# Filler banks ahead of block sums on VectorE, and filler skipped by a build-time account

## The chip, the cores and the metric

The kernel runs on one Trainium2 chip, the same program on its 8 cores, each with 2048 of the 16384 tokens and with no exchange between the cores. The metric is the device time in microseconds of the slowest core.

## What is computed

One transformer layer with pre-normalization on X of 2 x 8192 x 1024: an attention of which only the diagonal of the softmax is used, and a top-1 mixture of 8 experts.

```python
Q = (Q * scale).reshape(n, heads, l, d)           # heads 16, l 8192, d 64
...
scores = jnp.einsum('neax,nebx->neab', Q, K)
A = jax.nn.softmax(scores, axis=2)
diag = jnp.diagonal(A, axis1=2, axis2=3)
out = diag[..., None] * V
...
logits = xf @ Wr.T + br
expert_idx = jnp.argmax(logits, axis=-1)
h = jax.nn.relu(jnp.einsum('td,efd->etf', xf, W1) + b1[:, None, :])
y = jnp.einsum('etf,edf->etd', h, W2) + b2[:, None, :]
```

The reshape cuts the 8192 tokens in 16 heads of 512 tokens, each token standing for 16 rows of 64 values. So a head's scores are 8192 x 8192 products of depth 64, exponentiated and summed over the queries' side; beyond the sum only the diagonal is wanted.

## The kernel before, in words

A core takes its 2048 tokens in NR = 4 windows w of 512, a head each. A window has 64 rows r (4 tiles of 128 tokens times 16 groups `gb` of 64 columns, the keys), and each row has 16 score blocks of 128 x 512, one for each group `ga` of the queries: a matmul of 64 x 128 by 64 x 512 (L516).

**The slots.** TensorE writes score blocks three at a time (now and then four) into one half of PSUM, banks 0 to 2 or 4 to 6; such a step is a slot, numbered n, 1280 of them in all, 320 a window, 5 a row. ScalarE takes the exponential of the slot's blocks with one instruction and sums them on the way (L661 and L665). TensorE may write slot n only when ScalarE has finished n - 2 (`aE`). Row sums go to ZC.

**The block of VectorE.** From row PLAIN[w] on (18, 2, 2, 2) the 16th block of a row isn't given to ScalarE: after slot 0 of the row TensorE puts it into bank 3 (VBANK, L528), and VectorE evaluates a polynomial in place of the exponential and sums it, `power_sums`, three passes over 128 x 512 (L733, L736, L737). There are 232 such blocks. TensorE waits for `vX` before it writes the next one.

**The filler.** All other products of the stage are filler between the slots: transposes of the next window's input (`xlt`), the projections Q, K, V (`proj`, eight products of 128 x 512 each, L324), K with its halves swapped (`swap_k`, L337), the diagonal of the scores (`diag`: sums over the 64 columns of each group in f32, L347, and of the squares in bf16, L352), and for every tile of 128 tokens the `tail`: normalization of the diagonal, heads, output projection, layer norm, router. Every filler group ends in one PSUM bank and counts `pM`; VectorE takes the bank out and counts `vM`. During the slots the ring of filler banks is ONE_BANK, bank 7 alone, so TensorE can start a group only when VectorE has taken out the last one (`bank()` of TensorE, L277 to L283).

Filler is written as Python generators that yield a cost per product. A loop after each slot (L534 to L549) takes from them while `spare` is above zero:

```python
spare = min(spare + SPARE[size], SPARE[size] + 1.0)
begun = False
while spare > 0 and r >= hold:
    cost = next(fill, 0)
    if cost is None:
        if begun:
            break
```

A group that opens yields None first (`breath`), a pause yields 0 and ends the slot's filler, and a negative cost holds filler back until a row.

**VectorE's order** is written in Python too, and must take the banks in the order in which TensorE fills them. `ends()` (L285) notes for each bank how many blocks TensorE had issued when the group ended, in VBEFORE. `bank()` of VectorE (L745) first runs `power_sums_to(VBEFORE[kM])`, the sums of all these blocks, then waits for the bank. So the sums of a block stand ahead of the first bank that ends after it, whatever the distance.

**The experts.** When the four windows are done, tokens are gathered by expert and go through the two layers (L573 to L613 on TensorE, weights streamed by SP's queue). POOL's queue converts the weights to bf16 during the first half of the score stage.

Of the kernel before, what the change touches and what calls it, by code (L numbers as in the profile page):

```python
# [54 lines left out]

SPARE = {3: 1.5, 4: 2.5}

# [29 lines left out]
PLAIN = (18, 2, 2, 2)  # L87
VBANK = 3
ALL_BANKS = (7, 6, 5, 4, 3, 2, 1, 0)
ONE_BANK = (7,)  # L90
# [11 lines left out]
def build_nc():  # L102
# [26 lines left out]
    with ExitStack() as st:  # L129
# [119 lines left out]
        MARK = {}  # L249
        VBEFORE = []  # L250

# [22 lines left out]
        def _(e):  # L274
            ring, base, kM, nX = ALL_BANKS, 0, 0, 0

            def bank():  # L277
# [6 lines left out]

            def ends():  # L285

                VBEFORE.append(nX)

# [14 lines left out]
            def xlt(w, tc):  # L303
                yield from breath()
                b = bank()
                e.wait_ge(vXN, 4 * w + tc + 1)
                for c in range(DC):
                    mm = e.transpose(bf(b)[:, c * P:(c + 1) * P],
                                     XN[:, tc % 2, c * P:(c + 1) * P], IDB[:])
                    if c % 2 == 1 and c < DC - 1:  # L310
                        yield 1
                mm.then_inc(pM, 1)
                ends()
                MARK["xlt", w, tc] = kM
                yield 1

            def proj(w, g, mc):
                yield from breath()
                if w == 0 and mc == 0:
                    e.wait_ge(sW[g], 16)  # L320
                b = bank()
                e.wait_ge(vM, MARK["xlt", w, 3])
                for kc in range(DC):
                    mm = e.matmul(PS[:, b, :], WR[:, g, kc, mc * P:(mc + 1) * P], XLT[:, kc, :],  # L324
                                  start=(kc == 0), stop=(kc == DC - 1))
                    if kc < DC - 1:
                        yield 1
                mm.then_inc(pM, 1)
                ends()
                MARK["qkv"[g], w, mc] = kM  # L330
                yield 1

            def swap_k(w, c):
                yield from breath()
                b = bank()
                e.wait_ge(vM, MARK["k", w, c])
                e.matmul(PS[:, b, :], SWAP[:], KB[w % 2][:, c, :], start=True, stop=True).then_inc(pM, 1)  # L337
                ends()
                MARK["s", w, c] = kM
                yield 1  # L340

            def diag(w, c):
                yield from breath()
                b = bank()
                e.wait_ge(vPR, DC * w + c + 1)
                for t0 in range(4):
                    e.matmul(PS[:, b, 2 * t0:2 * t0 + 2],  # L347
                             PROD[:, c % 2, t0 * P:(t0 + 1) * P], GM2[:],
                             start=True, stop=True)
                yield 2  # L350
                for i in range(8):
                    mm = e.matmul(PS[:, b, 8 + 2 * i:10 + 2 * i],  # L352
                                  SQ[:, i // 4, i % 4 * P:(i % 4 + 1) * P], GM2B[:],
                                  start=True, stop=True)
                mm.then_inc(pM, 1)
                ends()
                MARK["d", w, c] = kM
                yield 2

            def bound(w):  # L360
# [4 lines left out]
                if w == 0:  # L365
                    e.wait_ge(sINB, N_INB)
                e.matmul(PS[:, b, 0:2 * P], ONEF[:], PROD[:, 0, 0:2 * P],
                         start=True, stop=True).then_inc(pM, 1)
                ends()
                MARK["b", w] = kM  # L370
# [27 lines left out]
            def router_sums():  # L398
# [7 lines left out]
                mm.then_inc(pM, 1)  # L406
                ends()
                yield 1

            def tail(w, t, pw, q):  # L410
# [4 lines left out]
                e.transpose(bf(b)[0:NG, 0:P], DGT[:], IDB[:]).then_inc(pM, 1)  # L415
                ends()
                rows = kM
                yield 1
                yield from pieces(pw, q, 0)
                for h in range(2):  # L420
# [7 lines left out]
                    mm.then_inc(pM, 1)  # L428
                    ends()
                    yield 1  # L430
# [4 lines left out]
                for hh in range(2):  # L435
# [9 lines left out]
                    mm.then_inc(pM, 1)  # L445
                    ends()
                    yield 1
                MARK["x1", w, t] = kM
                yield from pause(2)
                for hh in range(2):  # L450
# [9 lines left out]
                    mm.then_inc(pM, 1)  # L460
                    ends()
                    yield 2
# [4 lines left out]
                for c in range(DC):  # L467
                    mm = e.matmul(PS[:, b, 0:8], X1T[:, c, :], WRT[:, c, :],
                                  start=(c == 0), stop=(c == DC - 1))
                    if c < DC - 1:  # L470
                        yield 1
                mm.then_inc(pM, 1)
                ends()
                MARK["lg", w, t] = kM
# [7 lines left out]
                         start=True, stop=True).then_inc(pM, 1)  # L482
                ends()
                yield 1
# [6 lines left out]
            new_ring(ONE_BANK)  # L491
            n = 0
            for w in range(NR):
# [7 lines left out]
                for r in range(64):  # L501
# [6 lines left out]
                    for slot, size in enumerate(slots(w, r)):  # L508
# [14 lines left out]
                        if slot == 0 and r >= PLAIN[w]:  # L523
# [8 lines left out]
                            ga += 1  # L532
                            nX += 1
                        spare = min(spare + SPARE[size], SPARE[size] + 1.0)  # L534
                        begun = False
                        while spare > 0 and r >= hold:
                            cost = next(fill, 0)
                            if cost is None:
                                if begun:
                                    break  # L540
# [4 lines left out]
                            else:  # L545
                                spare -= cost
                                begun = True
# [174 lines left out]
        def _(e):  # L722
# [22 lines left out]
            def bank():  # L745

                nonlocal kM
                power_sums_to(VBEFORE[kM])
                kM += 1
                e.wait_ge(pM, kM)  # L750
                return ring[(kM - 1 - base) % len(ring)]
# [585 lines left out]
```

## Time and profile before

| | us |
|---|---|
| median of 3 runs | 2652.31 |
| lowest and highest | 2650.03, 2695.1 |
| the profiled execution, its own time | 2648.58 |
| its span, first to last instruction (core 2, the slowest) | 2646.8 |
| spans of the eight cores | 2637.2 to 2646.8 |
| mean granted TensorE clock of the cores | 0.743 to 0.756 |

Rows of a timeline give start us, duration us, engine, line, operation, out<-in, the number merged, and in brackets how long the engine was idle ahead of it and whom it waited for. PE is TensorE, DVE VectorE, ACT ScalarE. In rows of stretches each engine has its busy us with the number of instructions in brackets, in the order PE, PEld (weight loads), DVE, ACT, POOL, then the granted clock as a share of 2.4 GHz, the DMA share and GB/s. Products are pipelined on TensorE and their ends are modelled, so the starts are what to read; a row "x3" merges three.

### The profile page before, as it was taken

To read this page: it belongs to the slowest core of one execution; us is meant where nothing else is said; L and a number is where in the kernel's file an instruction comes from. 1 tells how busy PE (TensorE), PEld (TensorE's weight loads), DVE (VectorE), ACT (ScalarE), POOL (GpSimd) and SP (SyncE) were. 2 spreads that over 40 slices of the span, in tenths; PEclk is the share of its full clock that TensorE was granted. 3 is DMA by queue.
4 is the path that set the end of the run, shared out by engine and by line. 5 is a ranking of instruction groups with operands and counts; after the bars stand their busy time and mean duration, and the time that the engine had idled before them with its cause. 6 is when DMAs were issued, how large, how long until landed. Compare 5 with 4: busy or idle time off the path is not lost. (4 is left out here: it accounts for less than half of the span.)

```text
span 2646.8 us, 26601 instructions; the slowest of 8 cores (2637.2 to 2646.8 us)
## 1 busy us (share of the span) xinstructions
PE 2140.6 (81%) x10039; PEld 731.9 (28%) x10160; DVE 1011.1 (38%) x2502; ACT 1955.6 (74%) x2709; POOL 150.3 (6%) x202
## 2 busy tenths in 40 slices
PE   5877777777877877787778787887877599999998
PEld 2221111221111212211112121110111256666665
DVE  4224444445443444444434444443434312221221
ACT  2998999889999988999999889999999411111111
POOL 0000000000000000000010000000000101111101
PEclk9776686768686757676767667665555599999999
DMA  9999999999999999999930000012000269998995
GB/s 199 130 110 110 120 122 120 126 121 119 118 123 123 121 122 118 121 118 119 121 45 20 1 20 6 15 52 90 12 1 12 66 235 302 300 312 274 304 294 140
DMA packets 38860, 329.61 MB, mean 125 GB/s; under 512 B 8712, under 2 KB 9544, under 8 KB 26432
## 3 DMA queue, kind: packets, MB, share of 16 engines
q0 software_dynamic: 16000, 156.41, 50.1%
q1 hardware_dynamic: 22000, 171.30, 19.4%
q8 instruction: 83, 1.36, 0.2%
q14 instruction: 57, 0.47, 0.1%
q10 hardware_dynamic: 720, 0.08, 0.0%
HBM read 449.05 MB, written 157.63 MB: 229 GB/s over the span
## 5 line engine op out<-in xcount | busy, mean ns | idle before, releaser
L516 PE MATMUL PS<-AR 64*128 64x512 bf16 x3864 | 1103.9, 527 | 338.1 <-ACT EB L665 152.7
L665 ACT ACTIVATE EA<-PS 128x1536 bf16<-128x1536 f32 x580 | 870.6, 1501 | 77.3 <-PE PS L516 76.6
L665 ACT ACTIVATE EB<-PS 128x1536 bf16<-128x1536 f32 x580 | 870.2, 1500 | 59.2 <-PE PS L516 58.5
L516 PEld LDWEIGHTS PS<-AR 64*128 64x128 bf16 x3864 | 156.0, 101 | 992.3 <-ACT EB L665 407.7
L713 ACT ACTIVATE AR<-PS,PROD 128x320 bf16<-128x320 f32 x128 | 67.5, 527 | 453.8 <-PE PS L613 453.8
L733 DVE TENSOR_SCALAR_CACHE_REDUCE YV<-PS 128x512 f32<-128x512 f32 x232 | 160.4, 691 | 590.5 <-PE PS L528 586.8
L324 PE MATMUL PS<-XLT,WR 128*128 128x512 bf16 x710 | 291.3, 482 | 37.9 <-DVE VB L858 11.4
L590 PE MATMUL PS<-WR,AR 128*128 128x512 bf16 (+1 forms) x1223 | 226.3, 380 | 7.7 <-issue 7.1
L613 PE MATMUL PS<-AR,WR 128*128 128x0 bf16 x1600 | 179.0, 275 | 0.5 <-DVE AR L1010 0.5
L736 DVE SCALAR_TENSOR_TENSOR YV<-YV 128x512 f32<-128x512 f32 x232 | 160.6, 692 | 8.1
L737 DVE SCALAR_TENSOR_TENSOR YV<-YV 128x512 f32<-128x512 f32 x232 | 160.5, 692 | 7.9
L613 PEld LDWEIGHTS PS<-AR,WR 128*128 128x128 bf16 x1600 | 157.2, 99 | 22.0 <-issue 2.1
L324 PEld LDWEIGHTS PS<-XLT,WR 128*128 128x128 bf16 x768 | 62.5, 105 | 314.8 <-issue 249.5
L665 ACT ACTIVATION_READ_ACCUMULATOR EA<-PS 128x1 f32 x580 | 148.1, 255 | 0.0
L665 ACT ACTIVATION_READ_ACCUMULATOR EB<-PS 128x1 f32 x580 | 148.0, 255 | 0.0
L1043 DVE TENSOR_SCALAR AR<-PS,PROD 128x320 bf16<-128x320 f32 x128 | 70.5, 551 | 192.5 <-PE PS L613 192.5
L590 PEld LDWEIGHTS PS<-WR,AR 128*128 128x128 bf16 (+1 forms) x1248 | 101.5, 102 | 125.8 <-issue 11.1
L528 PE MATMUL PS<-AR 64*128 64x512 bf16 x232 | 124.7, 538 | 0.0
L661 ACT ACTIVATE EA<-PS,NEGD 128x1536 bf16<-128x1536 f32 (+1 forms) x60 | 103.6, 1727 | 2.5 <-PE PS L516 2.4
L661 ACT ACTIVATE EB<-PS,NEGD 128x1536 bf16<-128x1536 f32 x60 | 93.5, 1559 | 4.7 <-PE PS L516 4.5
L441 PE MATMUL PS<-WR,SA 128*128 128x512 bf16 x240 | 90.2, 441 | 8.3 <-issue 5.4
L1010 DVE COPY AR<-PS 128x1024 bf16<-128x1024 bf16 (+1 forms) x24 | 14.4, 602 | 198.3 <-PE PS L573 198.3
(134 smaller groups left out, 1312.9 us busy)
## 6 DMA issues: line engine op xcount, KB each, us to landing
w1b<-w1t POOLq DMA_DIRECT2D x64, 1024.0 KB, 19.6
w2b<-w2t POOLq DMA_DIRECT2D x64, 1024.0 KB, 19.5
WR<-w2b SPq DMA_DIRECT2D x26, 2048.0 KB, 12.3
WR<-w1b SPq DMA_DIRECT2D x25, 2048.0 KB, 12.6
XA<-w1b SPq DMA_DIRECT2D x7, 2048.0 KB, 11.7
XA<-w2b SPq DMA_DIRECT2D x6, 2048.0 KB, 15.4
XA<-x SPq DMA_DIRECT2D x16, 512.0 KB, 52.9
XR<-x SPq DMA_DIRECT2D x16, 512.0 KB, 57.5
```

Of the source, the lines that this page charges most:

```text
L324: mm = e.matmul(PS[:, b, :], WR[:, g, kc, mc * P:(mc + 1) * P], XLT[:, kc, :], start=(kc == 0), stop=(kc == DC - 1))
L441: mm = e.matmul(PS[:, b, :], SA[:, kc, :], WR[:, 3, kc, hh * 512:(hh + 1) * 512], start=(kc == 0), stop=(kc == DC - 1))
L516: mm = e.matmul(PS[:, (n % 2) * 4 + i, :], kb[w % 2][hp:hp + 64, gb // 2, t0 * P:(t0 + 1) * P], QB[w % 2][hp:hp + 64, ga // 2, :], start=T ...
L528: e.matmul(PS[:, VBANK, :], kb[w % 2][hp:hp + 64, gb // 2, t0 * P:(t0 + 1) * P], QB[w % 2][hp:hp + 64, ga // 2, :], start=True, stop=True, ...
L590: mm = e.matmul(PS[lo:lo + n, YB[ch][h % len(YB[ch])], :], HB[:, j, t0:t0 + n], w2[:, jj, h * 512:(h + 1) * 512], start=(j == 0), stop=(j ...
L613: mm = e.matmul(sums, w1[:, kc, (k % 8) * P:(k % 8 + 1) * P], toks, start=(kc == 0), stop=(kc == DC - 1))
L661: e.activation(EO[n % 2][:, 0:size * 512], scores, AF.Exp, bias=NEGD[:, w % 2, t0, gb:gb + 1], accum_out=ZC[:, w % 2, r, i:i + 1]).then_in ...
L665: e.activation(EO[n % 2][:, 0:size * 512], scores, AF.Exp, accum_out=ZC[:, w % 2, r, i:i + 1]).then_inc(aE, 1)
L733: e.tensor_scalar(YV[:], PS[:, VBANK, :], 1.0, 0.0, ALU.mult, ALU.add, accum_out=ZY[:, w % 2, r:r + 1]).then_inc(vX, 1)
L736: step(e.scalar_tensor_tensor(YV[:], YV[:], PA, YV[:], ALU.add, ALU.mult))
L737: e.scalar_tensor_tensor(YV[:], YV[:], PE4, YV[:], ALU.add, ALU.mult, accum_out=ZT[:, w % 2, r:r + 1]).then_inc(vS, 1)
L1043: e.tensor_scalar(HB[:, k, :], PS[:, MID + m % NMID, 0:COLS], B1C[:, ei * NF + k:ei * NF + k + 1], 0.0, ALU.add, ALU.max).then_inc(vCH, 1)
```

## The change

**VectorE.** TensorE now notes in VSLOTS the slot count at which each block was issued, and `ends` notes in GROUPS for every bank the slot count n and the number of blocks. VectorE's `bank()` runs, ahead of bank kM, the sums of all blocks that had been issued when the bank before it ended, and of those issued since only the ones at least LEAD = 2 slots before this bank's end. A block issued in the last slot or the one before it stands behind the bank. Over the whole program the next bank ends less than 2 slots behind a block for 83 of the 232 blocks in the old order of filler and for 86 in the new one.

**TensorE.** `ends(takes, then)` also keeps an account at build time of when VectorE will be free, in microseconds: 1.42 a slot, 2.2 for the sums of a block, `takes` for a bank (0.2 to 0.75), `then` for work behind it (0 to 2.2). At the opening of a group (None) the loop ends the slot's filler not only if filler has begun in this slot, but also if the account has the bank free later than 0.3 us past the slot. That second test alone ends the filler of 9 slots.

**SPARE.** The filler allowed behind a slot of three blocks is 1.65 instead of 1.5. The sum of filler costs in the 1280 slots is 1417 before and 1416 now. By the units in a slot:

| units in a slot | 0 | 1 | 2 | 3 | 4 |
|---|---|---|---|---|---|
| slots before | 408 | 462 | 295 | 95 | 20 |
| slots after | 491 | 292 | 376 | 112 | 9 |

```diff
-SPARE = {3: 1.5, 4: 2.5}
+SPARE = {3: 1.65, 4: 2.5}
...
+SLOT_US, SUMS_US, LEAD = 1.42, 2.2, 2
...
-        VBEFORE = []
+        GROUPS, VSLOTS = [], []
...
+            n, vector_free, bank_free, waiting = 0, 0.0, 0.0, []
...
-            def ends():
-
-                VBEFORE.append(nX)
+            def ends(takes, then=0.0):
+
+                nonlocal vector_free, bank_free
+                GROUPS.append((n, nX))
+                for at in waiting:
+                    if n - at >= LEAD:
+                        vector_free = max(vector_free, at * SLOT_US) + SUMS_US
+                bank_free = max(vector_free, n * SLOT_US) + takes
+                vector_free = bank_free + then
+                for at in waiting:
+                    if n - at < LEAD:
+                        vector_free += SUMS_US
+                waiting.clear()
...
-                ends()
+                ends(0.75, 0.7 if g == 1 else 0.0)
...
-                ends()
+                ends(0.4, 1.4)
...
                             nX += 1
+                            VSLOTS.append(n)
+                            waiting.append(n)
...
                             if cost is None:
-                                if begun:
+                                if begun or bank_free > n * SLOT_US + 0.3:
                                     break
...
             def bank():
 
                 nonlocal kM
-                power_sums_to(VBEFORE[kM])
+                end, _ = GROUPS[kM]
+                if kM > 0:
+                    power_sums_to(GROUPS[kM - 1][1])
+                power_sums_to(sum(1 for at in VSLOTS[:GROUPS[kM][1]] if end - at >= LEAD))
                 kM += 1
```

The other calls of `ends` get costs in the same way, and a line that set n to 0 is gone.

VectorE in the second window before, at the start of a tile's tail (the stretch of 958 to 975 us of the profile). YV rows are the sums of a block, WRS is the copy of the normalized rows' bank, AR written from PS with BKS is a key bank, PROD the product that follows it, AR by CAST the swapped key bank, NEGD the first read of the diagonal's bank:

```order
L733 TENSOR_SCALAR YV,ZY<-PS 128x512
L736 SCALAR_TENSOR_TENSOR YV<-YV 128x512
L737 SCALAR_TENSOR_TENSOR YV,ZT<-YV 128x512
L901 COPY WRS<-PS 16x128
L733 TENSOR_SCALAR YV,ZY<-PS 128x512
L736 SCALAR_TENSOR_TENSOR YV<-YV 128x512
L737 SCALAR_TENSOR_TENSOR YV,ZT<-YV 128x512
L844 TENSOR_SCALAR AR<-PS,BKS 128x512
L847 TENSOR_TENSOR PROD<-AR 128x512
L807 CAST AR<-PS 128x512
L809 TENSOR_SCALAR NEGD<-PS 128x4x2
```

The same place in the changed kernel:

```order
L921 COPY WRS<-PS 16x128
L750 TENSOR_SCALAR YV,ZY<-PS 128x512
L753 SCALAR_TENSOR_TENSOR YV<-YV 128x512
L754 SCALAR_TENSOR_TENSOR YV,ZT<-YV 128x512
L864 TENSOR_SCALAR AR<-PS,BKS 128x512
L867 TENSOR_TENSOR PROD<-AR 128x512
L827 CAST AR<-PS 128x512
L750 TENSOR_SCALAR YV,ZY<-PS 128x512
L753 SCALAR_TENSOR_TENSOR YV<-YV 128x512
L754 SCALAR_TENSOR_TENSOR YV,ZT<-YV 128x512
L829 TENSOR_SCALAR NEGD<-PS 128x4x2
```

The first group of sums has moved behind WRS. The second stands behind the key bank, because that group ends ahead of the block in the new order of filler, and behind the swap bank, which ends in the block's own slot. It now stands ahead of the diagonal's bank.

TensorE at the same place before, from the small transpose (IDB) that ends the group of WRS. PS<-AR x3 is a slot, PS<-XLT,WR are filler products of a key projection:

```order
L415 MATMUL PS<-IDB,DGT 16x128
L516 MATMUL PS<-AR 128x512 x3
L324 MATMUL PS<-XLT,WR 128x512 x3
L516 MATMUL PS<-AR 128x512 x3
L324 MATMUL PS<-XLT,WR 128x512
L516 MATMUL PS<-AR 128x512 x3
L324 MATMUL PS<-XLT,WR 128x512 x2
L516 MATMUL PS<-AR 128x512 x3
L324 MATMUL PS<-XLT,WR 128x512
L516 MATMUL PS<-AR 128x512 x3
L528 MATMUL PS<-AR 128x512
L324 MATMUL PS<-XLT,WR 128x512
```

And in the changed kernel:

```order
L431 MATMUL PS<-IDB,DGT 16x128
L531 MATMUL PS<-AR 128x512 x3
L340 MATMUL PS<-XLT,WR 128x512 x3
L531 MATMUL PS<-AR 128x512 x3
L340 MATMUL PS<-XLT,WR 128x512 x2
L531 MATMUL PS<-AR 128x512 x3
L340 MATMUL PS<-XLT,WR 128x512
L531 MATMUL PS<-AR 128x512 x3
L340 MATMUL PS<-XLT,WR 128x512 x2
L531 MATMUL PS<-AR 128x512 x3
L543 MATMUL PS<-AR 128x512
```

The eight products of the group stand behind four slots instead of five, and the group ends ahead of the next block instead of behind it.

## Rows read from the trace of the kernel before

**Rows 1.** The page: busy shares, and the span in 40 slices.
```profile
PE 2140.6 (81%) x10039; PEld 731.9 (28%) x10160; DVE 1011.1 (38%) x2502; ACT 1955.6 (74%) x2709; POOL 150.3 (6%) x202
...
ACT  2998999889999988999999889999999411111111
...
PEclk9776686768686757676767667665555599999999
```

**Rows 2.** Stretches: busy us and instructions of each engine, TensorE clock, DMA.
```profile
52.00:2078.00 2026.00, 1586.86 (x6115) 377.77 (x6191) 863.18 (x2205) 1882.35 (x2575) 83.18 (x143) 0.67 0.66 85
217.00:1700.00 1483.00, 1160.68 (x4577) 286.41 (x4638) 666.88 (x1700) 1355.54 (x1863) 68.53 (x124) 0.70 0.77 94
1700.00:2078.00 378.00, 293.73 (x988) 55.56 (x990) 151.88 (x400) 370.50 (x516) 6.76 (x4) 0.55 0.09 31
```

**Rows 3.** Timeline 958 to 967 us, all engines, one filler bank behind sums.
```profile
958.06 0.63 PE L528 MATMUL PS<-AR 64*128 64x512 bf16 x1
...
958.62 0.27 PE L415 MATMUL PS<-IDB,DGT 128*16 128x128 bf16 x1
...
958.84 1.54 ACT L665 ACTIVATE EB<-PS 128x1536 bf16<-128x1536 f32 x1
958.85 0.69 DVE L733 TENSOR_SCALAR_CACHE_REDUCE YV<-PS 128x512 f32<-128x512 f32 x1 [3.94 <-PE PS L528]
...
960.26 1.55 ACT L665 ACTIVATE EA<-PS 128x1536 bf16<-128x1536 f32 x1
...
960.93 0.21 DVE L901 COPY WRS<-PS 16x128 bf16<-16x128 bf16 x1
...
961.60 1.06 PE L324 MATMUL PS<-XLT,WR 128*128 128x512 bf16 x2 [1.47 <-DVE WRS L901]
...
962.59 1.03 PE L516 MATMUL PS<-AR 64*128 64x512 bf16 x3
...
963.66 1.45 ACT L665 ACTIVATE EB<-PS 128x1536 bf16<-128x1536 f32 x1 [1.75 <-PE PS L516]
...
964.10 1.03 PE L516 MATMUL PS<-AR 64*128 64x512 bf16 x3
...
966.03 1.03 PE L516 MATMUL PS<-AR 64*128 64x512 bf16 x3
...
967.10 1.45 ACT L665 ACTIVATE EB<-PS 128x1536 bf16<-128x1536 f32 x1 [0.39 <-PE PS L516]
```

**Rows 4.** Waits: who for whom, us in total, times, longest us.
```profile
DVE YV L733 <- PE PS L528: 586.8, 172, 7.6
...
ACT EA L665 <- PE PS L516: 76.6, 102, 2.6
...
ACT EB L665 <- PE PS L516: 58.5, 66, 3.2
...
PE PS L347 <- DVE AR L807: 24.8, 18, 2.3
```

**Rows 5.** Timeline of ScalarE: first and last of the 63 idle pieces.
```profile
224.94 1.45 ACT L665 ACTIVATE EA<-PS 128x1536 bf16<-128x1536 f32 x1 [1.38 <-PE PS L516]
...
1693.10 1.45 ACT L665 ACTIVATE EA<-PS 128x1536 bf16<-128x1536 f32 x1 [0.91 <-PE PS L516]
```

**Rows 6.** Timeline: the diagonal's sums at the upper clock, then at the lower.
```profile
429.94 1.05 PE L347 MATMUL PS<-GM,PROD 128*128 128x2 f32 x8 [1.92 <-DVE AR L807]
...
567.94 1.87 PE L347 MATMUL PS<-GM,PROD 128*128 128x2 f32 x8
...
570.81 1.45 ACT L665 ACTIVATE EB<-PS 128x1536 bf16<-128x1536 f32 x1 [1.02 <-PE PS L516]
```

**Rows 7.** Timeline 1042 to 1050 us: the swap bank behind sums, then a diagonal.
```profile
1042.35 0.60 PE L516 MATMUL PS<-AR 64*128 64x512 bf16 x3 [0.51 <-ACT EB L665]
...
1046.09 1.87 PE L347 MATMUL PS<-GM,PROD 128*128 128x2 f32 x8 [1.70 <-DVE AR L807]
...
1049.17 1.45 ACT L665 ACTIVATE EB<-PS 128x1536 bf16<-128x1536 f32 x1 [2.58 <-PE PS L516]
```

More of the change, by code:

```diff
@@ L312, in xlt @@
                 mm.then_inc(pM, 1)
-                ends()
+                ends(0.7)
                 MARK["xlt", w, tc] = kM
@@ L337, in swap_k @@
                 e.matmul(PS[:, b, :], SWAP[:], KB[w % 2][:, c, :], start=True, stop=True).then_inc(pM, 1)
-                ends()
+                ends(0.7)
                 MARK["s", w, c] = kM
@@ L355, in diag @@
                 mm.then_inc(pM, 1)
-                ends()
+                ends(0.4, 1.4)
                 MARK["d", w, c] = kM
@@ L368, in bound @@
                          start=True, stop=True).then_inc(pM, 1)
-                ends()
+                ends(0.3, 0.6)
                 MARK["b", w] = kM
@@ L406, in router_sums @@
                 mm.then_inc(pM, 1)
-                ends()
+                ends(0.2)
                 yield 1
@@ L415, in tail @@
                 e.transpose(bf(b)[0:NG, 0:P], DGT[:], IDB[:]).then_inc(pM, 1)
-                ends()
+                ends(0.2)
                 rows = kM
@@ L428, in tail @@
                     mm.then_inc(pM, 1)
-                    ends()
+                    ends(0.7)
                     yield 1
@@ L445, in tail @@
                     mm.then_inc(pM, 1)
-                    ends()
+                    ends(0.7, 0.7)
                     yield 1
@@ L460, in tail @@
                     mm.then_inc(pM, 1)
-                    ends()
+                    ends(0.7, 2.2 if hh == 1 else 0.0)
                     yield 2
@@ L472, in tail @@
                 mm.then_inc(pM, 1)
-                ends()
+                ends(0.5, 1.8)
                 MARK["lg", w, t] = kM
@@ L482, in tail @@
                          start=True, stop=True).then_inc(pM, 1)
-                ends()
+                ends(0.4, 1.0)
                 yield 1
@@ L491, in _ @@
             new_ring(ONE_BANK)
-            n = 0
             for w in range(NR):
```

## The prediction

> **What bounds the kernel now.** I read the page first: the busy shares and the forty slices [rows 1]. TensorE (PE) is busy 81% of the span, but ScalarE (ACT) and TensorE change places in it. Up to the 32nd slice ScalarE stands at 8 or 9 tenths while the granted TensorE clock wanders between 0.5 and 0.8; after it ScalarE falls to 1 tenth and TensorE is full at a clock of 0.9. So there are two stages: scores with their exponentials, then the experts. The change touches only code ahead of the experts.
>
> The stretches come next [rows 2]. From 52 to 2078 us, the 2026.0 us of the score stage, ScalarE works 1882.35 us and is idle 143.7. TensorE works 1586.86 us at a mean clock of 0.67, VectorE (DVE) only 863.18. ScalarE's own work can't shrink: where nothing holds it, one exponential starts 1.42 us after the other (958.84 and 960.26 in [rows 3]). So 143.7 us are all that a reordering can win here, and the question is what ends each piece of that idle. By the waits it is TensorE's scores of L516: 76.6 + 58.5 us in 168 waits [rows 4].
>
> A wait for TensorE doesn't say what TensorE waited for. I went along the timeline and put each idle piece of ScalarE over 0.08 us into one of two cases. In the first, TensorE had itself waited over 0.3 us for VectorE just ahead of the late scores. [Rows 3] show one. At 958.06 TensorE issues the score block that VectorE sums (L528), at 958.62 the small transpose that ends a filler group (L415). VectorE first does the block's three sums, from 958.85 to 960.9; only then comes WRS, the copy of 0.21 us that frees TensorE's one filler bank. TensorE stands 1.47 us at its next filler (961.60) and ScalarE starves for 1.75 us (963.66). In the second case TensorE waited for nobody and was too slow: at the lower clock, where three scores take 1.03 us, a step with two filler products takes 1.93 us (964.10 to 966.03), and one with a single product 1.51 (962.59 to 964.10).
>
> The count: 63 idle pieces, 87.7 us in sum, follow a wait for VectorE in which sums stood ahead of a bank that ended in their block's own slot or the next; [rows 5] show the first and the last. Another 112 pieces, 48 us, are of the second case. The last few us are waits without sums ahead.
>
> **The change part by part.**
>
> *VectorE's order.* In the orders of the two kernels 83 of 232 blocks have a bank that ends within LEAD of them before, 86 after, and those banks are now taken first. The copy at WRS could start at about 958.9 instead of 960.93, long before TensorE asks. Gross gain of this term: 87.7 us, with bounds of 0 and 87.7.
>
> What stays of it: the diagonal's sums in f32 (L347) are slow by themselves. At 567.94 no wait for VectorE precedes them, they take 1.87 us at the lower clock, and ScalarE is idle for 1.02 us after them [rows 6]. At 1046.09 a wait of 1.70 us and the same 1.87 us lead to one idle piece of 2.58 us [rows 7]. About 12 of the 63 pieces hold such a diagonal at the lower clock: 12 x 1.0 = +12 us.
>
> What comes new: the sums are not gone, they stand ahead of the bank behind. If that group is eight products it costs nothing, since it lasts four or five slots of 1.42 us against 2.1 us of sums. It costs where two short groups follow a block, which the new order has about five times in each of three windows and less in the fourth. Counted from the block's start, by [rows 3]: the first bank's matmuls end at 0.9, it is copied by 1.1 to 1.6, the sums end 2.1 later and the second bank's copy up to 0.7 after them, so at 3.5 to 4.4. TensorE asks for the bank at 3.4 (two slots on, plus 0.6). So these stalls are of 0 to 1.0 us where both groups end within a slot of the block; where they end in slots one and two, all but the sums moves a slot on and it is the same. With slack used up by a slow clock I take the upper end, 16 x 0.95 = +15 us, bounds 0 and 30. The swap bank ahead of a diagonal [rows 7] isn't among them: the diagonal ends two slots on.
>
> Queued behind the wait that is moved ahead are the sums, and for them TensorE's next block (five slots on) and the next filler. VectorE was idle for 3.94 us ahead of the sums at 958.85 [rows 3], so it has slack to wait in. The Trainium skill (TensorE: Matmul & The Clock Gate, section "Architectural detail: the array is 16× 32×32, not 1× 128×128") says that VectorE's queue is strictly first in, first out. That speaks against the change: sums can't slip past a bank that is late, and at its worst this is the first rival.
>
> *TensorE's account.* The test `bank_free > n * SLOT_US + 0.3` holds filler back in 9 of 1280 slots. At most that spares nine stalls of 1.5 us, at worst it takes filler from nine slots that is made up by slots of two at 0.5 us: -13 to +5 us. I take 0, the nearer row being the 0.5.
>
> *SPARE 1.65 for 1.5.* The filler's sum stays (1417 units), but it is packed denser: 376 slots with two units instead of 295, 292 with one instead of 462, 112 with three instead of 95, 9 with four instead of 20. At the lower clock a slot with one costs 1.51 - 1.42 = 0.09 us over ScalarE's step, with two 0.51, and each further product 0.42 more, so 0.93 and 1.35. That is 81 x 0.51 - 170 x 0.09 + 17 x 0.93 - 11 x 1.35 = 27 us, if every slot ran at the lower clock and the two score buffers took nothing up. The same prices make the filler of before cost 462 x 0.09 + 295 x 0.51 + 95 x 0.93 + 20 x 1.35 = 307 us, of which 48 were found. So I scale by 48/307: +4 us, bounds 0 and +27.
>
> *Behind a stall.* Of those 48 us, 19.8 (46 pieces) lie within 9 us after a stall on VectorE, as the 0.39 at 967.10 [rows 3]: both buffers had just run dry. Without the stall some are taken up: -8 us, bounds 0 and -20.
>
> *What is late next.* ScalarE's own 1882 us. The experts (from 2102 us) start when the stage ends and cost what they cost. The last filler of a window stands five slots earlier than before, so no rest is left for a window's end.
>
> **Sum.** -87.7 + 12 + 15 + 0 + 4 - 8 = -64.7 us against the profiled execution, 2648.6 us by its own time (span 2646.8 and 1.8 around it): 2584. The median of the runs shown is 2652.3, 3.7 us above that execution, which sits near the lowest of the three (2650.0); I forecast 2586, 2.5% under the median.
>
> **Rivals.**
>
> *The stall comes back a bank later.* Sums stand in order, and the deferred ones meet the tails' short groups (row transposes, two of heads, two of X1T, the counts). For it: VectorE's waits for blocks, 586.8 us in 172 [rows 4], show that it stands at the head of its queue most of the time, so each wait in the wrong place counts. Against: most groups are eight products. With half of the 87.7 left: -44 + 12 + 8 = -24, 2625 us.
>
> *The clock follows.* Three scores at 1042.35 take 0.60 us, the upper level of 2.4 GHz; after TensorE stood 1.70 us, the diagonal at 1046.09 takes 1.87 us against 1.05 at the upper level [rows 6, 7], so it went to 1.2 GHz around a stall. If stalls hold the clock down, most of the slow-TensorE idle and the diagonals' 12 us go as well: -87.7 + 15 - 35 = -108, 2541 us at the far end and 2560 in the middle. Against: in the last stretch the clock is 0.55 with ScalarE busy 370.50 of 378 us [rows 2], so it also falls where filler is thin. The Trainium skill says in the same page, section "A second HAM failure mode: psum-queue depth-cycling", that small idles between groups of matmuls make the clock swing; by that rule the time would be this rival's.
>
> *Slower: TensorE becomes the bound.* Most stalls only hid that TensorE is behind at 1.2 GHz, so the reorder wins 10 us, and the denser filler costs its whole 27. The place is the runs of eight-product groups, keys and values. It decides once the clock of 217 to 1700 us, now 0.70 [rows 2], falls towards 0.55. 2648.6 - 10 + 27 = 2666 us. Against: TensorE stood 1.47 us at 961.60 with nothing to do [rows 3].
>
> *The change doesn't do what it says.* The account's slots of 1.42 us hold only while ScalarE never idles, and it skips in 9 slots alone. Then nearly all of the gain is the reorder's, and the time is the forecast's.
>
> **How the numbers follow.** The forecast's case (2568 to 2604) 0.52, the stall that returns 0.25, the clock 0.17, slower than before 0.06. Four fifths of the forecast's case lie under 2599, which is 2% under the median, and all of the clock's case: 0.42 + 0.17 = 0.59 for faster by over 2% (about what a measurement of this kernel can tell from no change); 0.02 over 2705; the rest within. The range holds the forecast's case, the clock's from its middle and most of the stall's: 2550 to 2630.
>
> **What would show it.** Right: ScalarE's waits for L516 fall from 135 us to 60 to 80; TensorE's 24.8 us at L347 for VectorE [rows 4] fall under 8; nobody waits over 1 us for WRS; the clock of 217 to 1700 us stays within 0.05 of 0.70. Wrong: many waits of about 1 us at the second group behind a block; idle of ScalarE without a wait of TensorE grown from 48 us beyond 70; a clock near 0.8.

## The result, and the profile after

The changed kernel takes 2588.89 us (median of 4 runs, 2588.46 to 2589.30) against 2655.06 for the kernel before (4 runs). The ratio is 0.9757, with a 95% interval of 0.9738 to 0.9776: 2.4% faster. The forecast was 2586. Now and then an execution of any of these kernels shows one die at a lower clock and takes some per cent longer (one of the four before took 2695.1 us); the medians here count such executions, the ratios leave them out.

The page first, with its busy shares, ScalarE's slices and the granted clock, beside [rows 1]:

```profile
PE 2096.4 (81%) x10046; PEld 724.6 (28%) x10160; DVE 1008.5 (39%) x2502; ACT 1946.1 (75%) x2709; POOL 149.2 (6%) x202
...
ACT  2999999999999998999998989999999211111110
...
PEclk9787686768677766776685758656555699999999
```

ScalarE's slices of the score stage are mostly 9 now, where 8 and 9 took turns. Next the stretches, cut where the stage ends now, with the columns of [rows 2]:

```profile
52.00:2017.00 1965.00, 1543.87 (x6124) 371.21 (x6192) 861.71 (x2210) 1875.49 (x2578) 82.12 (x143) 0.69 0.69 88
217.00:1640.00 1423.00, 1132.75 (x4565) 279.88 (x4622) 662.97 (x1696) 1349.11 (x1865) 67.91 (x124) 0.71 0.81 99
1640.00:2017.00 377.00, 283.39 (x964) 53.87 (x966) 150.37 (x402) 367.18 (x513) 6.75 (x4) 0.56 0.09 29
```

The two cuts don't lie alike: the last exponential ends at 2080.33 us before, past the cut at 2078, and at 2015.20 now, ahead of the cut at 2017. With each stage taken to that end, it lasts 1963 us instead of 2028, which is 65.1 less. ScalarE works 1875.49 us in it, before 1884.75, and is idle 87.7, before 143.6. So 55.8 us of the gain are idle and 9.3 are ScalarE's own busy time, which the prediction had as a thing that can't shrink. Why that fell is open; it doesn't go with the number of idle pieces, which is 180 in e2 and 144 in e1, at 1877.8 and 1877.3 us of busy time. The clock of the middle stretch went from 0.70 to 0.71.

The last exponential of the stage, before and then changed:

```profile
2078.69 1.64 ACT L665 ACTIVATE EB<-PS 128x1536 bf16<-128x1536 f32 x1
```

```profile
2013.56 1.64 ACT L682 ACTIVATE EB<-PS 128x1536 bf16<-128x1536 f32 x1
```

It starts 65.1 us earlier, and the span is 60.2 us shorter. So some 5 us were given back behind it, 568.1 us to the span's end before and 573.0 now; TensorE's wait for the gathered tokens (DMA into AR from xt2d) makes 2.8 of them, 12.8 us before and 15.6 now:

```profile
PE PS L590 <- DMA AR<-xt2d,PAD: 15.6, 2, 15.1
```

The waits of the changed kernel, as in [rows 4] (L682 is L665 before, L531 is L516, L363 is L347, L750 is L733):

```profile
DVE YV L750 <- PE PS L543: 354.8, 118, 5.0
...
ACT EB L682 <- PE PS L531: 48.8, 84, 3.2
...
ACT EA L682 <- PE PS L531: 30.6, 68, 1.0
...
PE PS L363 <- DVE AR L827: 15.1, 12, 2.5
```

ScalarE waits 79.4 us for the scores, before 135.1. VectorE's idle ahead of the sums fell from 586.8 to 354.8 us: much of it now stands ahead of the bank that it takes first (ahead of WRS 65.4 us instead of 15.1, for one).

With the idle pieces of ScalarE sorted as in the prediction (over 0.08 us; "VectorE" where TensorE had just waited for it over 0.3 us), here counted over the timelines of the kernels that the argument uses:

| kernel | all pieces, us | behind VectorE | TensorE alone | own-slot banks behind sums | sums between key and swap |
|---|---|---|---|---|---|
| before | 178, 142.0 | 66, 94.0 | 112, 48.0 | 62 | 0 |
| changed | 164, 86.7 | 9, 17.1 | 155, 69.6 | 0 | 6 |
| e1 order alone | 144, 101.8 | 25, 47.1 | 119, 54.6 | 0 | 9 |
| e2 SPARE alone | 180, 123.2 | 45, 63.9 | 135, 59.3 | 53 | 0 |
| e3 no account | 164, 95.8 | 16, 27.8 | 148, 68.1 | 0 | 6 |
| e4 SPARE 1.5 | 147, 108.9 | 31, 56.6 | 116, 52.2 | 0 | 15 |
| e5 pairs | 144, 66.2 | 2, 2.6 | 142, 63.5 | 0 | 0 |
| e8 SPARE 1.8 | 133, 80.3 | 17, 28.2 | 116, 52.1 | 0 | 9 |
| e10 pairs, 1.8 | 121, 59.7 | 9, 6.9 | 112, 52.7 | 0 | 0 |

The last two columns are counted in the kernels' orders, not in time: banks that end in their block's own slot with its sums ahead of them, and places where deferred sums stand between a key's bank and the swap's bank one slot later.

The place of [rows 3] in the changed kernel, on the timeline:

```profile
924.41 0.63 PE L543 MATMUL PS<-AR 64*128 64x512 bf16 x1
...
924.97 0.27 PE L431 MATMUL PS<-IDB,DGT 128*16 128x128 bf16 x1
...
925.28 0.21 DVE L921 COPY WRS<-PS 16x128 bf16<-16x128 bf16 x1 [4.02 <-PE PS L431]
925.42 0.67 DVE L750 TENSOR_SCALAR_CACHE_REDUCE YV<-PS 128x512 f32<-128x512 f32 x1
...
926.80 1.06 PE L340 MATMUL PS<-XLT,WR 128*128 128x512 bf16 x2 [0.33 <-issue]
...
928.87 1.45 ACT L682 ACTIVATE EB<-PS 128x1536 bf16<-128x1536 f32 x1 [0.62 <-PE PS L531]
```

The copy WRS stands 0.3 us behind the transpose that ends its group and the sums follow it. TensorE's next filler starts in its turn at 926.80, without a wait for VectorE. ScalarE still idles 0.62 us at 928.87: at the lower clock the step with two filler products is too long, the second case of the prediction, and this time nobody waited.

A place of the other kind stayed. The block at 504.53, the key's bank, the swap product and the diagonal:

```profile
504.30 0.60 PE L531 MATMUL PS<-AR 64*128 64x512 bf16 x3 [0.51 <-ACT EA L682]
...
504.53 0.38 PE L543 MATMUL PS<-AR 64*128 64x512 bf16 x1
...
505.48 0.75 DVE L864 TENSOR_SCALAR AR<-PS,BKS 128x512 bf16<-128x512 f32 x1 [4.79 <-PE PS L340]
...
506.29 0.39 PE L353 MATMUL PS<-AR,SWAP 128*128 128x512 bf16 x1
...
506.88 0.68 DVE L750 TENSOR_SCALAR_CACHE_REDUCE YV<-PS 128x512 f32<-128x512 f32 x1
...
508.94 0.68 DVE L827 CAST AR<-PS 128x512 bf16<-128x512 f32 x1
...
509.68 1.87 PE L363 MATMUL PS<-GM,PROD 128*128 128x2 f32 x8 [1.92 <-DVE AR L827]
...
511.48 1.03 PE L531 MATMUL PS<-AR 64*128 64x512 bf16 x3
...
512.55 1.45 ACT L682 ACTIVATE EB<-PS 128x1536 bf16<-128x1536 f32 x1 [2.59 <-PE PS L531]
```

The key's bank passed the sums (505.48). The swap's product ended at 506.7, a slot behind the key's group, and the sums stand ahead of its bank, so the copy comes at 508.94. TensorE stands 1.92 us ahead of the diagonal and ScalarE idles 2.59. Three scores took 0.60 us ahead of the wait and 1.03 after it: the clock was at 2.4 GHz before TensorE stood still and at 1.2 behind, and the diagonal takes 1.87 us. There are six such places, all with scores of 0.60 us ahead of the wait. At three the diagonal takes 1.05 us and ScalarE then idles 1.95 to 2.03; at the other three it takes 1.87 and ScalarE idles 2.59 to 3.20.

### The profile page after: what moved, and what is told of

Same layout as the page of the kernel before. It is cut to its first block and busy times, and to the rows that moved or that the text cites. A ratio compares the mean times of both kernels' runs of the same rounds, so it can differ in the third digit from the quotient of the medians.

```text
span 2586.6 us, 26615 instructions; the slowest of 8 cores (2574.1 to 2586.6 us)
## 1 busy us (share of the span) xinstructions
PE 2096.4 (81%) x10046; PEld 724.6 (28%) x10160; DVE 1008.5 (39%) x2502; ACT 1946.1 (75%) x2709; POOL 149.2 (6%) x202
## 5 line engine op out<-in xcount | busy, mean ns | idle before, releaser
L531 PE MATMUL PS<-AR 64*128 64x512 bf16 x3864 | 1084.4, 519 | 382.6 <-ACT EA L682 169.5
L682 ACT ACTIVATE EB<-PS 128x1536 bf16<-128x1536 f32 x580 | 871.9, 1503 | 50.2 <-PE PS L531 48.8
L682 ACT ACTIVATE EA<-PS 128x1536 bf16<-128x1536 f32 x580 | 873.2, 1506 | 32.2 <-PE PS L531 30.6
L531 PEld LDWEIGHTS PS<-AR 64*128 64x128 bf16 x3864 | 155.8, 100 | 1081.1 <-ACT EB L682 442.6
L750 DVE TENSOR_SCALAR_CACHE_REDUCE YV<-PS 128x512 f32<-128x512 f32 x232 | 159.5, 687 | 358.9 <-PE PS L543 354.8
L340 PE MATMUL PS<-XLT,WR 128*128 128x512 bf16 x709 | 262.0, 452 | 15.6 <-issue 12.4
L682 ACT ACTIVATION_READ_ACCUMULATOR EA<-PS 128x1 f32 x580 | 152.2, 262 | 0.0
L682 ACT ACTIVATION_READ_ACCUMULATOR EB<-PS 128x1 f32 x580 | 150.8, 260 | 0.0
L543 PE MATMUL PS<-AR 64*128 64x512 bf16 x232 | 125.9, 543 | 0.0
## 6 DMA issues: line engine op xcount, KB each, us to landing
XR<-x SPq DMA_DIRECT2D x16, 512.0 KB, 60.2
```

Of the source, the lines that this page charges most:

```text
L531: mm = e.matmul(PS[:, (n % 2) * 4 + i, :], kb[w % 2][hp:hp + 64, gb // 2, t0 * P:(t0 + 1) * P], QB[w % 2][hp:hp + 64, ga // 2, :], start=T ...
L543: e.matmul(PS[:, VBANK, :], kb[w % 2][hp:hp + 64, gb // 2, t0 * P:(t0 + 1) * P], QB[w % 2][hp:hp + 64, ga // 2, :], start=True, stop=True, ...
L682: e.activation(EO[n % 2][:, 0:size * 512], scores, AF.Exp, accum_out=ZC[:, w % 2, r, i:i + 1]).then_inc(aE, 1)
L750: e.tensor_scalar(YV[:], PS[:, VBANK, :], 1.0, 0.0, ALU.mult, ALU.add, accum_out=ZY[:, w % 2, r:r + 1]).then_inc(vX, 1)
```

## The experiments

Ratios are to the kernel before on the same chip. The chips differ: before took 2655.2 us in e1 to e4, 2666.1 in e5 to e8, 2653.2 in e9 to e12. So kernels of different groups are set beside each other by ratio only. That ratios carry was tried with one kernel only, the changed one, which was measured again beside e10 to e12 (e9); it wasn't run on the chip of e5 to e8.

**e1, the new order alone.**

```diff
-SPARE = {3: 1.65, 4: 2.5}
+SPARE = {3: 1.5, 4: 2.5}
...
-                                if begun or bank_free > n * SLOT_US + 0.3:
+                                if begun:
```

> VectorE's new order alone: SPARE 1.5 and no account. Theory of the order (the stalls on VectorE behind sums were the idle, and moving the bank ahead of the sums is the whole gain): 2592 us, within 10, and ScalarE's waits for the scores of L531 at 70 to 90 us. Rival of the density (the gain comes in good part from denser filler, or from where 1.65 puts the ends of groups): 2610 us or more. Rival of the account (the 9 skipped slots move the ends of all later groups away from blocks): 2600 us or more.

2607.41 us, ratio 0.9831 (0.9807 to 0.9854). That lies between the theory's 2592 and the rival's 2610, above both the time and the waits that the theory gave. It also lies where the rival of the account put it (2600 or more); e3 speaks against that one. Its waits, from the trace:

```profile
ACT EA L682 <- PE PS L531: 58.1, 82, 3.4
...
ACT EB L682 <- PE PS L531: 36.0, 52, 3.4
...
PE PS L363 <- DVE AR L827: 20.5, 12, 2.5
```

58.1 + 36.0 = 94.1 us, not 70 to 90. Of the 47.1 us behind VectorE 28 belong to nine places of this shape (timeline, at 1.2 GHz):

```profile
450.23 0.61 PE L353 MATMUL PS<-AR,SWAP 128*128 128x512 bf16 x1
...
450.76 0.68 DVE L750 TENSOR_SCALAR_CACHE_REDUCE YV<-PS 128x512 f32<-128x512 f32 x1
...
452.83 0.69 DVE L827 CAST AR<-PS 128x512 bf16<-128x512 f32 x1
...
453.57 1.87 PE L363 MATMUL PS<-GM,PROD 128*128 128x2 f32 x8 [1.77 <-DVE AR L827]
...
456.66 1.45 ACT L682 ACTIVATE EB<-PS 128x1536 bf16<-128x1536 f32 x1 [3.28 <-PE PS L531]
```

It is the shape of the changed kernel's 504 to 512 us, with 3.28 us of idle for one place. Another 12.9 us stand where TensorE waited for a bank of a tail's heads (SA) with deferred sums ahead of it. These are the pairs of short groups that the prediction had priced; in e3 they still cost 7.7 us, and in the changed kernel nothing.

**e2, SPARE 1.65 alone.**

```diff
-SPARE = {3: 1.5, 4: 2.5}
+SPARE = {3: 1.65, 4: 2.5}
```

> The kernel before with SPARE 1.65 and nothing else. In its order 119 blocks have a bank ending within a slot behind them, before 83, 53 of them in the block's own slot, before 62. Theory of the order: the stalls stay and the denser filler costs a little, 2650 to 2670 us. Rival of the density: 2640 us or less.

2631.15 us, ratio 0.9907 (0.9889 to 0.9924): faster by 0.9%, and both my sign here and that of the prediction were wrong. ScalarE's waits for scores:

```profile
ACT EB L665 <- PE PS L516: 58.8, 78, 2.3
...
ACT EA L665 <- PE PS L516: 54.0, 91, 2.5
```

112.8 us instead of 135.1. The table above says where: the pieces behind VectorE fell from 66 to 45, and 94.0 to 63.9 us, while TensorE's own grew from 48.0 to 59.3. My count of 119 blocks with a bank within a slot behind them pointed the other way. The count of banks in the own slot alone, 62 before and 53 here, has the right sign, and e7 tests it. It doesn't have the size: 62 banks went with 94.0 us, about 1.5 each, and nine fewer would be some 14 of the 30 us.

**e3, the changed kernel without the account.**

```diff
-                                if begun or bank_free > n * SLOT_US + 0.3:
+                                if begun:
```

> The changed kernel without the test of the account: new order and SPARE 1.65. Theory of the order: within 6 us of the changed kernel, 2583 to 2595 us, since the account skips only 9 slots. Rival of the account: 2600 us or more, because 119 blocks stand behind a bank instead of 86 and more of the deferred sums meet a short group.

2593.96 us, ratio 0.9773 (0.9755 to 0.9790), inside the theory's span. The 0.16% to the changed kernel's 0.9757 is less than the intervals.

**e4, the changed kernel with SPARE 1.5.**

```diff
-SPARE = {3: 1.65, 4: 2.5}
+SPARE = {3: 1.5, 4: 2.5}
```

> The changed kernel with SPARE 1.5: new order and account. Theory of the order: 2588 us, within 8; the thinner filler gives back 4 us of the idle in which TensorE waits for nobody (69.7 us over 155 pieces in the changed kernel, 48 over 112 before). Rival of the density: 2600 us or more.

2614.20 us, ratio 0.9849 (0.9828 to 0.9870): the rival's side. The idle of TensorE alone did fall, 69.6 to 52.2 us, more than the 4 expected; what came in is behind VectorE, 17.1 to 56.6 us, with 15 sums between a key's bank and the swap's instead of 6. So most of SPARE's worth in this kernel goes with where it lets groups end.

**e5, the rule of pairs.** On VectorE, in `bank()`:

```diff
-                end, _ = GROUPS[kM]
-                if kM > 0:
-                    power_sums_to(GROUPS[kM - 1][1])
-                power_sums_to(sum(1 for at in VSLOTS[:GROUPS[kM][1]] if end - at >= LEAD))
+                end, count = GROUPS[kM]
+                if (kM > 0 and count and count == GROUPS[kM - 1][1]
+                        and end - GROUPS[kM - 1][0] <= 1 and end - VSLOTS[count - 1] <= 2):
+                    power_sums_to(count - 1)
+                else:
+                    if kM > 0:
+                        power_sums_to(GROUPS[kM - 1][1])
+                    power_sums_to(sum(1 for at in VSLOTS[:count] if end - at >= LEAD))
```

> The changed kernel with one more rule on VectorE: where a bank follows within a slot of the bank that passed a block's sums, and no block came between, it passes them too (TensorE's order is untouched). Theory of short groups (what is left of the stalls on VectorE, 9 pieces and 17 us, is mostly the sums between a key's bank and the swap's bank, 6 places): these pieces shrink from 14.6 us to the diagonal's own 5, 2579 us, within 5. Rival of the late sums (they now stand ahead of the diagonal's bank and the next block): 2588 us or more, with new waits of TensorE at the key projections or of the block.

2585.55 us, ratio 0.9716 (0.9687 to 0.9744). By ratio that is 2580 us on the chip of e1 to e4, where 2579 was expected. The interval still touches the changed kernel's first one (0.9738 to 0.9776), so the trace has to help. Over the eight cores ScalarE waits 52.5 to 67.4 us for L531 here, and 73.5 to 81.3 in the changed kernel. The waits of the slowest core:

```profile
ACT EB L682 <- PE PS L531: 34.5, 75, 0.8
...
ACT EA L682 <- PE PS L531: 26.4, 57, 1.0
...
PE PS L363 <- DVE AR L831: 2.5, 6, 0.9
```

TensorE's wait at L363 went from 15.1 to 2.5 us, and what is behind VectorE is 2.6 us in two pieces. The rule moves sums at 21 places in all, the six between key and swap and the 15 tail pairs. The same place as above, 504 us in the changed kernel:

```profile
502.38 0.39 PE L353 MATMUL PS<-AR,SWAP 128*128 128x512 bf16 x1
...
502.97 0.68 DVE L831 CAST AR<-PS 128x512 bf16<-128x512 f32 x1
...
503.57 0.68 DVE L750 TENSOR_SCALAR_CACHE_REDUCE YV<-PS 128x512 f32<-128x512 f32 x1
...
503.79 1.05 PE L363 MATMUL PS<-GM,PROD 128*128 128x2 f32 x8
```

The swap's copy (L831) stands ahead of the sums, the diagonal follows it with no wait of TensorE, and takes 1.05 us: the clock stayed at 2.4 GHz here, where it had gone to 1.2 around the stall. Of the six places five have 1.05 us now and one 1.38.

**e6, a bf16 diagonal.** The product Q*K is rounded to bf16 and summed by bf16 matmuls, so the diagonal of the scores is coarser.

```diff
-                             PROD[:, c % 2, t0 * P:(t0 + 1) * P], GM2[:],
+                             PROD[:, c % 2, :].bitcast(BF16)[:, t0 * P:(t0 + 1) * P], GM2B[:],
...
-                    e.tensor_tensor(PROD[:, c % 2, :], QB[w % 2][:, c, :], KB[w % 2][:, c, :],
+                    e.tensor_tensor(PROD[:, c % 2, :].bitcast(BF16)[:, 0:WT], QB[w % 2][:, c, :], KB[w % 2][:, c, :],
```

> The changed kernel with the product Q*K rounded to bf16 and summed over 64 columns by bf16 matmuls in place of f32, so the diagonal of the scores is a little coarser. Theory of the slow clock's step (ScalarE idles about 1 us after each diagonal that takes 1.87 us at 1.2 GHz, and 2 to 3 us with a stall ahead): L363 falls from 40.8 us busy to about 11, the time to 2576 us, within 6. Rival of the buffers (they take up the diagonal, and the idle pieces have other causes): 2586 us or more.

2579.80 us, ratio 0.9693 (0.9664 to 0.9721), by ratio 2574 on the other chip: the theory's 2576. L363 in the groups of the changed kernel and then of this one (busy us, mean ns, idle before):

```profile
L363 PE MATMUL PS<-GM,PROD 128*128 128x2 f32 x256 | 40.8, 282 | 15.6 <-DVE AR L827 15.1 <-DVE SQ L837 0.4
```

```profile
L363 PE MATMUL PS<-GM2B,PROD 128*128 128x2 bf16 x128 | 8.2, 168 | 11.8 <-DVE AR L827 11.7
```

8.2 us instead of 40.8. All idle is 67.6 us instead of 86.7.

**e7, LEAD 1.**

```diff
-SLOT_US, SUMS_US, LEAD = 1.42, 2.2, 2
+SLOT_US, SUMS_US, LEAD = 1.42, 2.2, 1
```

> The changed kernel with LEAD 1: only banks that end in the block's own slot pass the sums (53 places), not those a slot later (66). Theory of the own slot (only those cost before: 62 of them beside 63 idle pieces): 2592 us, within 8. Rival: banks a slot later cost half a us each as well, 2615 us or more.

2595.57 us, ratio 0.9752 (0.9723 to 0.9780), by ratio 2589: as expected, and no different from LEAD 2. The constant stands in the account too, so TensorE's order of filler isn't quite the changed kernel's either: 53 banks in their block's own slot and 66 a slot later, where it has 50 and 36. With those 66 left behind the sums, 15 pieces and 21.2 us stand behind VectorE, 7 of them and 16.3 us at diagonals. So 5 us at most fall to the other banks a slot later: what costs is a bank in the block's own slot, and the swap's bank right behind a key's.

**e8, SPARE 1.8.**

```diff
-SPARE = {3: 1.65, 4: 2.5}
+SPARE = {3: 1.8, 4: 2.5}
```

> The changed kernel with SPARE 1.8. Theory of the places (denser filler helped only by where groups end; here sums stand between a key's and the swap's bank 9 times instead of 6, and TensorE-bound idle grows): 2600 us, within 8. Rival of the density (denser is better by itself): 2585 us or less.

2584.14 us, ratio 0.9707 (0.9683 to 0.9730), by ratio 2577: the rival's side. ScalarE's waits:

```profile
ACT EA L682 <- PE PS L531: 40.5, 60, 2.8
...
ACT EB L682 <- PE PS L531: 34.4, 62, 3.4
```

Half of the theory held: nine sums between key and swap, and nine pieces of 2.2 to 3.5 us at them. The other half did not: idle of TensorE alone is 52.1 us and not above 69.6.

**e9, the changed kernel once more**, on the chip of the next three, unedited.

> The changed kernel itself, on the chip of the three beside it, so that they can be set against it. Ratio to before 0.9757 within 0.003 if ratios carry from chip to chip; then SPARE 1.8 and the rule of pairs (0.9707 and 0.9716 on another chip) were really faster than it by half a per cent. If it comes out at 0.972 or less, they were not.

2590.32 us, ratio 0.9771 (0.9752 to 0.9790). That is the first result again within the intervals. If ratios carry to the chip of e5 to e8 as well, e5, e6 and e8 were faster than it, e5's interval only just clear of this one. On that chip itself the nearest to the changed kernel is e7, and e5 took 10 us less than e7.

**e10, pairs and SPARE 1.8.** The edits of e5 and e8 together.

> The changed kernel with the rule of pairs and SPARE 1.8. In its order no sums stand ahead of a bank that ends within a slot of the one before. Theory of the two parts (the rule of pairs takes away the 9 stalls ahead of diagonals that SPARE 1.8 has, 24 us of idle of which 9 are the diagonals' own; SPARE 1.8 keeps the 52 us of TensorE-bound idle): 20 us under the changed kernel, within 6. Rival (the two gains are the same one, about 12 us): 8 to 13 us under it.

2560.15 us, ratio 0.9660 (0.9641 to 0.9679): 30 us under the changed kernel, more than either side expected.

```profile
ACT EB L682 <- PE PS L531: 26.4, 57, 1.3
...
ACT EA L682 <- PE PS L531: 24.2, 54, 1.2
...
PE PS L363 <- DVE AR L831: 3.5, 9, 0.8
```

50.6 us of waits are left, 52.7 us of idle is TensorE's alone, as it was in e8. The gains of e5 and e8 add up rather than overlap.

**e11, pairs and bf16, SPARE 1.65.** The edits of e5 and e6 together.

> The rule of pairs and the bf16 diagonal at SPARE 1.65. Theory of the short groups (both took the same 14.6 us of idle, ahead of and in the diagonals): 14 us under the changed kernel, within 4, hardly more than each alone. Rival (the sum of both): 20 us or more under it.

2568.85 us, ratio 0.9684 (0.9661 to 0.9707): 21 us under the changed kernel. By the number that is the rival's side, but e6 alone has 0.9693. The rule of pairs adds nothing measurable to the bf16 diagonal, as the theory had it; its 14 us were too few because the bf16 diagonal alone is worth more than them.

**e12, all three.**

> All three: rule of pairs, bf16 diagonal, SPARE 1.8. Theory: the diagonals' own 9 us go on top of e10, 28 us under the changed kernel, within 7. Rival: TensorE-bound idle takes their place, not more than 3 us under e10.

2556.81 us, ratio 0.9641 (0.9613 to 0.9669): 33.5 us under the changed kernel, as the theory's range had it, but only 3.3 under e10 and not 9. That is inside the intervals, so theory and rival aren't told apart. The bf16 diagonal is worth nothing measurable once the stalls are gone and SPARE is 1.8. The best versions beat both kernels: e10 with the arithmetic unchanged, e12 with the coarser diagonal.

## Why the prediction was right, and where its terms were not

That the time came out so near, 2586 for 2588.9, is luck: two terms were off by 24 and 19 us and their errors cancelled. In us, from the ratios times 2655 (e1, then e3 against e1, then the changed kernel against e3; intervals of some 6 us each):

| part | predicted | measured |
|---|---|---|
| VectorE's order (with what stays, what comes new and what lies behind a stall) | -68.7 | -45 |
| SPARE 1.65 | +4 | -15 (alone -25) |
| the account | 0 | -4, not told from 0 |
| sum | -64.7 | -64 |

*What bounds the kernel: right, but for one thing.* The score stage, ScalarE's idle in it, the 63 pieces. All that the reorder was meant to take went: no own-slot bank stands behind sums any more, and the WRS stall of [rows 3] is gone. Waits of ScalarE at L531 of 79.4 us are inside the 60 to 80 given, at its upper edge (73.5 to 81.3 over the eight cores), and TensorE's own idle, 69.6 us, is just short of the 70 that was named as a sign of being wrong. TensorE's wait at the diagonal was to fall under 8 us and is 15.1: that one missed. And "ScalarE's own work can't shrink" was wrong: its busy time fell by 9.3 us, which is part of the luck, as in the trace the idle fell by 55.8 us only and not by 64.7.

*What comes new: the right sum, in the wrong place.* The step read "It costs where two short groups follow a block" and put 15 us on pairs at tiles' tails, and said "The swap bank ahead of a diagonal isn't among them". That looked only at a block whose own slot ends the swap. Where the own slot or the next ends the key's group, the swap comes one slot on and the sums, with the key's PROD ahead of them, fall exactly between. At SPARE 1.5 nine such places cost 28 us of idle (e1), in the changed kernel six cost most of 14.6. The tail pairs, 15 in the changed kernel's order, cost nothing there: no piece behind VectorE stands at them. With other orders of filler they did cost, 12.9 us in e1 and 7.7 in e3. e5 took the sums away from both kinds; as only the six places between key and swap had idle to lose, and it went there (14.3 us) while the time fell as expected, it shows this cause. TensorE's own idle fell by 6 us beside it.

*Behind a stall: wrong in sign for the order alone.* The step gave -8 us, as slow slots just behind a stall were to be taken up by full buffers. TensorE's own idle rose instead, from 48.0 to 54.6 us (e1). It isn't shown why. That and the 47.1 us behind VectorE are why the order alone brought 45 us and not 68.7.

*SPARE: wrong in sign.* The price of density was right in direction (TensorE's own idle rose 11 us in e2, 13.5 from e1 to e3, where +4 was given). What the step left out is that SPARE decides in which slot a group ends relative to the block of each row, five slots apart. Against the kernel before it took own-slot banks from 62 to 53 and 30 us off the idle behind VectorE (e2). With the new order the idle behind VectorE fell by 19 us (e1 to e3), and with the account by 39.5 (e4 to the changed kernel, 15 places to 6). The orders of filler held these counts before any run; I had counted the blocks within two slots, 83 and 86, and that count does not separate what costs from what doesn't (e7).

*The account: right.* It acts in nine slots. At 1.65 its worth can't be told from nothing, and at 1.5 it is no gain either: 0.9849 against 0.9831. In the traces the heads' 7.7 us of e3 are gone with it.

*The rivals.* The stall that comes back did so, for 17.1 us and not for 44, and seven of the nine pieces stand at a diagonal, not at the tails' short groups. With the order alone (e1) it was 47.1 us, about what this rival had. The clock followed a little: 0.67 to 0.69 over the stage. It is real at single places, 1.87 against 1.05 us for the diagonal of the place at 504 us with and without its stall, but the idle of TensorE alone rose instead of going away. By the Trainium skill's rule on micro-idles (TensorE: Matmul & The Clock Gate, "A second HAM failure mode: psum-queue depth-cycling") the clock swings with such stalls. Three of the changed kernel's six stalls ahead of a diagonal agree, with the level down right behind them; the 2541 to 2560 us that I gave to it did not come. TensorE did not become the bound. The Trainium skill's rule on VectorE's strict order (TensorE: Matmul & The Clock Gate, section "Architectural detail: the array is 16× 32×32, not 1× 128×128") is what the 1.92 us wait for the swap's copy at 509.68 shows: sums between two banks hold up the second. The 15 us allowed for it were of the right size, for the wrong groups.

*Open.* Why TensorE's own idle is 69.6 us at SPARE 1.65 and 52 at both 1.5 and 1.8. By the prices at 1.2 GHz, 1.8 should have cost most. No run separates the packing from the clock here.

## What to carry to other kernels

When one in-order engine serves two customers, count in the program's order which of its long jobs stand ahead of a result that somebody needs within the job's length, job by job and bank by bank; banks in the block's own slot (62, 53) and sums between key and swap (15, 9, 6, 0) went with the stalls from run to run, though not at one price: nine such places went with 47.1 us behind VectorE in e1 and with 28.2 in e8. The looser count, within two slots, did not go with them. A pacing constant that looks like a rate also shifts where things fall: before pricing a change of it by density, look at where it puts the ends of groups against whatever repeats. And a reorder by one place moves the stall to the next short group, so the rule has to cover the chain, as the rule of pairs did for another half per cent, and with SPARE 1.8 for 1.1%.

## What the runs showed of the hardware that was not expected

The prediction had one place where a stall of TensorE cost more than itself [rows 7]. The traces show how regular that is. Of the changed kernel's six stalls of 1.9 to 2.5 us ahead of a diagonal, three had the f32 diagonal behind them at 1.87 us, as the granted level had gone from 2.4 to 1.2 GHz around the wait, and ScalarE idled up to 3.20 us. Three had it at 1.05 us, and ScalarE idled about 2.0. So a stall of this length can take the level down before the next work and needn't. With the same work and no such stall (e5) none of the six took 1.87: five took 1.05 and one 1.38.
